# Leaf determinants on ScalarE, count steps laced beside them, and the last graphs' first products moved

## The chip, the core and the metric

The kernel runs on one core of a Trainium2 chip. The metric is the device time of the whole kernel in microseconds. All data is float32.

## What is computed

Two layers of a graph network run over 128 graphs of 120 nodes with 512 features. Both use the same matrix `adj`, and its Laplacian is diagonalized once (`U`). The reference, cut:

```python
degv = A.sum(axis=0) + A.sum(axis=1) - jnp.diagonal(A)
dinv = degv ** (-0.5)
Ln = dinv[:, None] * (jnp.diag(degv) - A) * dinv[None, :]
_, U = jnp.linalg.eigh(Ln)
agg = jnp.einsum('vn,bvd->bnd', U, features)
h = jax.nn.relu(agg @ W1 + b1)
x = h @ W2 + b2
# attention over pooled positions: g, theta, phi, softmax, wo, batch norm -> w_y
z = w_y + x
return jnp.einsum('nv,bvd->bnd', U, z) + z
# outside, for each of the two layers:
h = jnp.maximum(_layernorm(x), 0.0)
x = x + gnn(h, adj, weights of the layer)
```

## The kernel before

The program has four stages, one behind the other.

1. **Tridiagonal form** (to about 493 us). 118 Householder steps on the 120x120 matrix. Beside them ScalarE, TensorE and GpSimd do the first products of layer 0 for graphs 0 to 110 (`BESIDE` = 111): mean, squares, centring, transposition, product with `W1`, and scaling by the inverse standard deviation; the result goes to `hw_dram`.
2. **Eigenvalues and leaf vectors** (about 494 to 1131 us), in which the change lies.
3. Vectors of the whole matrix, signs and weights (to about 1177 us).
4. **The main stage**: 256 layer steps, pipelined, to the end at 3441.5 us.

Stage 2 laces two chains of small VectorE operations. The first is the **sweeps**: 30 QL sweeps over the eight 15x15 leaf matrices at once (tiles of 8 partitions, one leaf each). `sweep(k)` is a generator; every `yield from q(...)` issues a group of independent operations and makes the next group wait for them (semaphore `chainq`), and one such group is a **tick**. A sweep has 53 ticks (`QS`): 17 up to the scaled matrix `DE`, then 29 for the leading determinants `det[i]`, for i from 14 to 0, each from the one before (`de = DE[:, :, i] * det[i+1]`, L1203, then `det[i] = de - de`, L1205), then 7 for the new diagonal, and for `cs2`, whose square root ScalarE takes (`cosines`). In the determinants' ticks stand also the four groups of `turn(k-1)`, which applies the sweep before to the vectors `Zl` with values that TensorE spread (`spread`). GpSimd works in `beside(k)` from `leafside` to `leafsided`, and in `rotation(k)` behind the cosines.

The second is the **counts**: in six rounds Sturm sequences are evaluated at trial points, in four segments of 15 rows; `m(...)` is a count step with its semaphore `chainm`. A row has two steps: `u_b` (L1271) from TensorE's value in PSUM and the new `hist` (L1273), behind which `w_b` of the next row (L1264) is issued unwaited. ScalarE takes signs (`signs`, L694) and differences (`differ`, L699) of half a segment each, TensorE compares neighbours between them (L433, L434) and sums (L440). A round has 176 steps: 43 for the first segment (3 real, 10 empty, 30 real), 34 for each of the other three, 7 that join the halves, 18 empty ones, and 6 for the counts, the first of which waits for `counted` (L1300). A step that is empty issues nothing.

The order is given by `clock()`: it runs over the ticks and says on which of them a count step goes beside the sweep's group. All engines walk the same clock, so it also fixes where in ScalarE's and TensorE's queues signs, differences and products stand. Before, 1056 count steps lie evenly on 24 x 53 ticks: 44 in each sweep, 14 of them on the 17 ticks ahead of the determinants, 24 on the 29 of the determinants, 6 on the last 7. A round takes four sweeps. In the last six sweeps (24 to 29) the **pivots**, one chain of 478 VectorE steps, are spread evenly over the ticks, and graphs 111 to 127 have their first products there, three to a sweep, with places given by `beside_sweep`.

Of the kernel before, what the change touches and what calls it, by code (L numbers as in the profile page):

```python
# [40 lines left out]
ROUNDS = 6  # L41
# [43 lines left out]
def build(nc, ins, out):  # L85
# [3 lines left out]
    with ExitStack() as ctx:  # L89
# [70 lines left out]
        root, unit, de = sb("root", B, 1), sb("unit", B, 1), sb("de", B, 2, 2)  # L160
# [5 lines left out]
        for L in range(2):  # L166
# [28 lines left out]
            leafq1 leafr1 leafq2 leafr2 leafq3 leafr3 leafcs leafz leafend leafflag leafmore leafov leafside leafsided leafbc revin revout sidechain lnchain bnchain  # L195
# [17 lines left out]
        QS = 53  # L213
# [18 lines left out]

        def clock():
# [16 lines left out]
        def beside_sweep(k, g):  # L250

            for place, graph in enumerate(beside_sweeps(k)):
                if 0 <= g - (15 + 12 * place) < 13:
                    yield graph, g - (15 + 12 * place)
# [121 lines left out]
        def _(pe):  # L376
# [89 lines left out]
            for (k, g), (r, seg, i) in clock():  # L466
                if g == 8 and k:
                    spread(k - 1)
                for graph, stage in beside_sweep(k, g):
                    if stage == 3:  # L470
                        turned_over(graph)
                    elif stage == 7:
                        times_W1(graph, range(NC))
                if r is None:
                    continue
                n = SEGS * r + seg
                late = JOINTSTEPS if seg == SEGS else 0
                if seg == 0 and i in (-7, -6):
                    less_diagonal(r, 0, i + 7)
                if seg and i == 3 + late:  # L480
                    pe.wait_ge(S["signs"], n)
                    pe.wait_ge(S["agreed_half"], n)
                    neighbours(seg - 1, HALF, LEAF)
                if seg + 1 < SEGS and i in (7, 27):
                    less_diagonal(r, seg + 1, i // 20)
                if seg and i == (16 if seg < SEGS else 13 + late):
                    pe.wait_ge(S["agreed"], n)
                    counts(seg - 1, range(HALF, LEAF)).then_inc(S["counted"], 1)
                if seg < SEGS and i == 22:
# [128 lines left out]
        def _(act):  # L618
# [69 lines left out]

            def signs(r, seg, first, last, s_from, s_to):
# [11 lines left out]
            for (k, g), (r, seg, i) in clock():  # L701
# [6 lines left out]
                for graph, stage in beside_sweep(k, g):  # L708
                    if stage == 0:
                        mean(graph)  # L710
                    elif stage == 1:
                        squares(graph)
                    elif stage == 2:
                        centred(graph)
                    elif stage == 6:
                        turned(graph)
                    elif stage == 12:
                        scaled(graph)
# [21 lines left out]
            with act.If(some > 0):  # L740
                with act.Fori(0, MORE) as j:
                    shift_root(j + SWEEPS)
                    unit_root(j + SWEEPS)
                    cosines(j + SWEEPS)
# [66 lines left out]
        def _(pool):  # L811
# [82 lines left out]
            for k in range(SWEEPS):  # L894
                for g in beside_sweeps(k)[:1]:
                    inverse_std(g)
                beside(k)
                for g in beside_sweeps(k)[1:]:
# [36 lines left out]
        def _(dve):  # L935
# [164 lines left out]
            zero = [small, nots, csf, cs2, scos, ssin, DE, gA, gB, two2, pick, det2, Xe, Ye, snew, xw]  # L1100
# [49 lines left out]
            def sweep(k, turning=iter(())):  # L1150
# [428 lines left out]
```

## Time and profile before

| | |
|---|---|
| median of 3 runs | 3437.06 us (3435.44 to 3438.87) |
| the profiled execution | 3443.29 us, its span 3441.5 us |
| TensorE busy | 3026.2 us (88%) |
| VectorE busy | 2804.8 us (81%) |
| ScalarE busy | 1434.5 us (42%) |
| GpSimd busy | 761.3 us (22%) |

Shares over the whole span say little here, since the stages have different limits; the stretch from 494 to 1130 us is to be read by itself. In the rows further down an operation's name is the line of the kernel before; a time is that of its start from the span's start, then its duration. A number in brackets is idle time of the engine ahead of it, with what ended it.

### The profile page before, as it was taken

What the parts mean: (1) busy time and instruction counts of PE and PEld (TensorE: products, weight loads), DVE (VectorE), ACT (ScalarE), POOL (GpSimd) and SP (SyncE); (2) the same over time, 40 slices, a digit from 0 to 9 for tenths busy, and PEclk for the clock granted to TensorE, in tenths of its full rate; (3) what the DMA queues carried; (4) which work ended last, traced back from release to release, by engine and by line L of the source; (5) the groups of instructions that cost most, each with busy time, mean ns of one, the idle gap of its engine ahead of it and who ended that gap; (6) DMA issues with size and microseconds to landing.
All of it is one profiled execution on the core that took longest, in us unless ns stands there. A gap on an engine that the chain in (4) does not pass through costs nothing.

```text
span 3441.5 us, 51520 instructions
## 1 busy us (share of the span) xinstructions
PE 3026.2 (88%) x12398; PEld 2040.6 (59%) x12398; DVE 2804.8 (81%) x10477; ACT 1434.5 (42%) x4403; POOL 761.3 (22%) x2145
## 2 busy tenths in 40 slices
PE   5777966666644499999999999999999999999998
PEld 4666853333333366666666666666666666666665
DVE  6888679999999788877778778887778787888776
ACT  4777631111124144444444444444444444444443
POOL 1211113333333022221122221222112222222221
PEclk9999667776755699999999999999999999999999
DMA  3223210000001044444444444444444444444444
GB/s 102 84 85 85 73 40 1 1 1 1 1 15 43 30 136 151 150 155 151 152 151 150 155 152 151 153 150 153 153 151 152 150 152 154 151 153 152 147 151 139
DMA packets 408990, 385.71 MB, mean 112 GB/s; under 512 B 34367, under 2 KB 329347, under 8 KB 408691
## 3 DMA queue, kind: packets, MB, share of 16 engines
q1 hardware_dynamic: 408691, 382.41, 35.9%
q8 instruction: 104, 1.70, 0.2%
q14 instruction: 195, 1.60, 0.1%
HBM read 208.74 MB, written 173.54 MB: 111 GB/s over the span
## 4 chain that ended last, share of the span: by engine, by line
PE 70%; DVE 22%; ACT 4%; issue 3%; DMA 0%; SPq 0%; DVEq 0%; ACTq 0%; POOL 0%; POOLq 0%
PE ps_f L610 14%; PE ps_e L566 6%; PE ps_c L587 6%; PE ps_u L603 6%; PE ps_a L577 6%; PE ps_u L604 6%; PE ps_u L584 6%; PE ps_h L572 3%; PE ps_w L597 3%; PE ps_h L592 3%; PE ps_a L557 2%; PE ps_f L393 2%; DVE sb_hist L1273 1%; DVE sb_w_b L1264 1%; PE ps_f L400 1%
## 5 line engine op out<-in xcount | busy, mean ns | idle before, releaser
L1521 DVE STREAM_TRANSPOSE sb_turned_p<-sb_prob 128x512 f32<-128x512 f32 x512 | 549.1, 1113 | 47.7 <-POOL sb_prob L928 19.6
L610 PEld LDWEIGHTS ps_f<-sb_key,sb_x 121*128 121x128 f32 x2048 | 516.5, 323 | 93.9 <-issue 62.3
L772 ACT ACTIVATE sb_prob<-ps_f,sb_nmax 128x256 f32<-128x256 f32 x1024 | 474.7, 471 | 132.1 <-DVE sb_nmax L1553 132.1
L610 PE MATMUL ps_f<-sb_key,sb_x 121*128 121x256 f32 x2048 | 515.7, 395 | 0.4 <-ACT sb_key L801 0.3
L928 POOL TENSOR_TENSOR sb_prob<-sb_prob,sb_rinv 128x512 f32<-128x512 f32 x256 | 267.6, 1045 | 847.2 <-DVE sb_rinv L1531 847.2
L1553 DVE TENSOR_REDUCE sb_nmax<-ps_f 128x4 f32<-128x1024 f32 x256 | 313.4, 1224 | 75.7 <-PE ps_f L610 62.5
L1516 DVE TENSOR_REDUCE sb_phi<-ps_a 128x256 f32<-128x512 f32 x256 | 177.0, 692 | 155.2 <-PE ps_a L577 140.4
L781 ACT ACTIVATE sb_h<-ps_h,sb_b 128x120 f32<-128x120 f32 x256 | 92.5, 361 | 503.3 <-PE ps_h L562 459.2
L584 PE MATMUL ps_u<-sb_x,sb_UTI 120*120 120x512 f32 x512 | 263.2, 595 | 5.5 <-DVE sb_xs L1548 5.5
L1535 DVE TENSOR_TENSOR sb_x<-ps_c,sb_b 120x512 f32<-120x512 f32 x256 | 177.1, 692 | 109.0 <-PE ps_c L587 98.1
L566 PE MATMUL ps_e<-sb_x,sb_gT 121*128 121x512 f32 x512 | 264.5, 599 | 0.4 <-DVE sb_x L1535 0.4
L603 PE MATMUL ps_u<-sb_probT,sb_val 128*120 128x512 f32 x512 | 262.8, 595 | 1.2 <-DMA sb_probT<-prob_dram 1.2
L587 PE MATMUL ps_c<-sb_W,sb_h 128*120 128x512 f32 x512 | 262.8, 594 | 0.5 <-ACT sb_h L781 0.5
L577 PE MATMUL ps_a<-sb_x,sb_pT 121*128 121x512 f32 x512 | 261.8, 593 | 0.0
L604 PE MATMUL ps_u<-sb_probT,sb_val 128*120 128x512 f32 x512 | 261.4, 592 | 0.0
L914 POOL TENSOR_TENSOR sb_ln<-sb_mv,sb_lneps 120x1 f32<-120x1 f32 x128 | 24.5, 192 | 959.7 <-DVE sb_mv L1505 959.7
L801 ACT ACTIVATE sb_key<-ps_h 121x256 f32<-121x256 f32 x256 | 98.4, 385 | 285.1 <-PE ps_h L592 285.1
L400 PE MATMUL ps_f<-sb_W,sb_aggT 128*120 128x128 f32 x1024 | 201.4, 333 | 11.2 <-ACT sb_aggT L646 11.2
L772 ACT ACTIVATION_READ_ACCUMULATOR sb_prob<-ps_f,sb_nmax 128x1 f32 x1024 | 206.1, 201 | 0.0
L786 ACT ACTIVATE sb_aggT<-ps_a 128x480 f32<-128x480 f32 x128 | 73.1, 571 | 301.9 <-PE ps_a L557 301.9
L1516 DVE TENSOR_REDUCE sb_gp<-ps_e 128x256 f32<-128x512 f32 x256 | 175.7, 686 | 8.9 <-PE ps_e L566 1.8
L1548 DVE SCALAR_TENSOR_TENSOR sb_xs<-ps_u,sb_ushift,sb_xs 120x512 f32<-120x512 f32 x256 | 174.3, 681 | 8.9 <-PE ps_u L604 8.9
(476 smaller groups left out, 5990.6 us busy)
## 6 DMA issues: line engine op xcount, KB each, us to landing
prob_dram<-sb_turned_p SPq DMA_DIRECT2D x256, 512.0 KB, 3.0
sb_probT<-prob_dram SPq DMA_DIRECT2D x1024, 128.0 KB, 3.0
sb_xs<-in_x_dram SPq DMA_DIRECT2D x256, 240.0 KB, 3.3
out_dram<-sb_xs SPq DMA_DIRECT2D x128, 240.0 KB, 3.4
hw_dram<-sb_hwo SPq DMA_DIRECT2D x128, 60.0 KB, 1.6
sb_hw<-hw_dram SPq DMA_DIRECT2D x128, 60.0 KB, 2.6
sb_W<-in_L_gnn_W_dram SPq DMA_DIRECT2D x4, 256.0 KB
sb_b<-in_L_gnn_b_dram SPq DMA_DIRECT2D x2, 240.0 KB
```

The source lines that it names most:

```text
L566: mm(b_e[0:HID, :], w[layer(Y)]["gT"][:, :], x2[0:N + 1, Y % XB, :], start=True, stop=True).then_inc(S["gpp"], 1)
L577: mm(b_a[0:HID, :], w[layer(Y)]["pT"][:, :], x2[0:N + 1, Y % XB, :], start=True, stop=True).then_inc(S["phip"], 1)
L584: mm(b_u[0:N, :], UTI[:, :], x2[0:N, V % XB, :], start=True, stop=False)
L587: mm(b_c[0:N, :], h1[:, X % 2, :], w[layer(X)]["W2"][:, :], start=True, stop=True).then_inc(S["x2p"], 1)
L603: mm(b_u[0:N, :], val[:, V % 4, 0:N], probT[:, V % 2, 0, :], start=False, stop=False)
L604: mm(b_u[0:N, :], val[:, V % 4, N:2 * N], probT[:, V % 2, 1, :], start=False, stop=True).then_inc(S["out"], 1)
L610: last = mm(b_f[:, c * NPOOL:(c + 1) * NPOOL], x2[0:N + 1, Y % XB, c::ROWCH], key[:, Y % 2, :], start=True, stop=True)
L772: e = A(prob[:, Z % 2, c, :], b_f[:, c * NPOOL:(c + 1) * NPOOL], ACT.Exp, bias=nmax[:, Z % 2, c:c + 1], accum_out=rsum[:, Z % 2, c:c + 1])
L928: P.tensor_tensor(prob[:, Z % 2, :, 0:128], prob[:, Z % 2, :, 0:128], rinv[:, Z % 2, :].unsqueeze(2).to_broadcast([128, ROWCH, 128]), ALU. ...
L1516: reduce(t_pool[:, Y % 2, :], pairs(bank), AX.X, ALU.max).then_inc(S[s_to], 1)
L1521: V.transpose(turned_p[:, Z % 2, 4 * half:4 * half + 4, :].rearrange("p f (x c) -> p f c x", c=ROWCH), prob[:, Z % 2, :, half * 128:(half ...
L1553: reduce(nmax[:, Y % 2, :], b_f[:, :].rearrange("p (k m) -> p k m", m=NPOOL), AX.X, ALU.max, negate=True).then_inc(S["nmax"], 1)
```

## The change

The determinants go to ScalarE. `neg_e` is the negative of `DE[:, 1]`; then each level is two instructions, `det[i] = DE[0, i] * det[i+1] + neg_t` and `neg_t = neg_e[i] * det[i+1]`, and the next level waits for both (`detchain`). The chain begins with `leafside` and ends with `leafdet`, for which VectorE waits ahead of L1225, in front of the last seven groups.

A sweep has 61 ticks: 18 ahead of the determinants, 36 (`DET_TICKS`) in which the sweep issues nothing on VectorE but the four groups of `turn`, and 7 behind. A count step goes on each of the 36 ticks, and 8 more on the other 25 (`counts_go_on`), so 44 to a sweep as before. Pivot steps stay spread evenly. On ScalarE one level stands on every second tick from tick 18 on. Graphs 111 to 127 move to the first three sweeps of each round, one to a sweep: mean, squares and centring at tick 54, transposition and the product with `W1` on TensorE at ticks 2 and 18 of the next sweep, the copy at 16 and the scaling at 54.

```diff
-        QS = 53
+        QS, BEFORE_DET, AFTER_DET = 61, 18, 7
...
+        def counts_go_on(g):
+
+            if BEFORE_DET <= g < BEFORE_DET + DET_TICKS:
+                return True
+            at, others = g if g < BEFORE_DET else g - DET_TICKS, BEFORE_DET + AFTER_DET
+            return (at + 1) * OTHER_STEPS // others > at * OTHER_STEPS // others
+
...
-                yield divmod(t, QS), next(steps) if (t + 1) * MS // TICKS > t * MS // TICKS else (None, None, None)
+                yield divmod(t, QS), next(steps) if counts_go_on(t % QS) else (None, None, None)
...
-            first = BESIDE + 3 * (k - ROUNDS * SWEEPS_ROUND)
-            return [g for g in range(first, first + 3) if BESIDE <= g < GRAPHS]
...
+            first = BESIDE + k - k // SWEEPS_ROUND
+            return [first] if k >= 0 and k % SWEEPS_ROUND < SWEEPS_ROUND - 1 and first < GRAPHS else []
...
+            LAST = n15 - 1
+
+            def determinant(k, i):
+
+                if i == LAST:
+                    act.sem_clear(S["detchain"])
+                    act.wait_ge(S["leafside"], k + 1)
+                    A(neg_e[:, :], DE[:, 1, 0:n15], ACT.Copy, scale=-1.0).then_inc(S["detchain"], 1)
+                act.wait_ge(S["detchain"], 2 * (LAST - i) + 1)
+                if i:
+                    A(det[:, i:i + 1], DE[:, 0, i:i + 1], ACT.Identity, scale=det[:, i + 1:i + 2],
+                      bias=neg_t[:, 1 - i % 2:2 - i % 2]).then_inc(S["detchain"], 1)
+                    A(neg_t[:, i % 2:i % 2 + 1], neg_e[:, i:i + 1], ACT.Copy, scale=det[:, i + 1:i + 2]).then_inc(S["detchain"], 1)
+                else:
+                    A(det[:, 0:1], DE[:, 0, 0:1], ACT.Identity, scale=det[:, 1:2], bias=neg_t[:, 1:2]).then_inc(S["leafdet"], 1)
...
+                elif BEFORE_DET <= g < BEFORE_DET + 2 * n15 and (g - BEFORE_DET) % 2 == 0:
+                    determinant(k, LAST - (g - BEFORE_DET) // 2)
+                for graph in beside_sweeps(k - 1):
+                    if g == BEFORE_DET - 2:
+                        turned(graph)
+                    elif g == QS - AFTER_DET:
+                        scaled(graph)
+                for graph in beside_sweeps(k):
+                    if g == QS - AFTER_DET:
                         mean(graph)
-                    elif stage == 1:
                         squares(graph)
-                    elif stage == 2:
                         centred(graph)
...
-                for i in range(LAST, -1, -1):
-
-                    if i == LAST:
-                        yield from q(copy(det[:, LAST:n15], Dscl[:, LAST:n15]), copy(de[:, i % 2, 1:2], Es[:, LAST:n15]),
-                                     V.reciprocal(C(11), C(11)), where(dbase[:, :], inwin2[:, :], dprev[:, :]))
-                        dve.sem_inc(S["leafside"], 1)
-                    else:
-                        yield from q(TT(de[:, i % 2, :], DE[:, :, i], det[:, i + 1:i + 2].to_broadcast([B, 2]), ALU.mult),
-                                     *(next(turning, ()) if i < LAST - 4 else ()))
-                        yield from q(TT(det[:, i:i + 1], de[:, i % 2, 0:1], de[:, 1 - i % 2, 1:2], ALU.subtract))
-
+                yield from q(V.reciprocal(C(11), C(11)), where(dbase[:, :], inwin2[:, :], dprev[:, :]))
+                dve.sem_inc(S["leafside"], 1)
+                for idle in range(DET_TICKS):
+                    yield from q(*(next(turning, ()) if idle >= 8 else ()))
+                dve.wait_ge(S["leafdet"], k + 1)
                 dve.wait_ge(S["leafsided"], k + 1)
```

VectorE at the start of the determinants of sweep 9, before:

```order
L1193 TENSOR_SCALAR sb_qc<-sb_qc 8x1
L1271 TENSOR_TENSOR sb_u_b<-ps_c,sb_hist 120x64
L1199 COPY sb_det<-sb_DE 8x1
L1199 COPY sb_de<-sb_DE 8x1
L1200 RECIPROCAL sb_qc<-sb_qc 8x1
L1112 COPY_PREDICATED sb_q_dbase<-sb_q_inwin,sb_q_dprev 8x15
L1203 TENSOR_TENSOR sb_de<-sb_DE,sb_det 8x2
L1273 TENSOR_TENSOR sb_hist<-sb_w_b,sb_u_b 120x64
L1264 TENSOR_TENSOR sb_w_b<-sb_hist,sb_lessf 120x64
L1205 TENSOR_TENSOR sb_det<-sb_de 8x1
```

and now (L1288, L1290 and L1281 are the old L1271, L1273 and L1264):

```order
L1216 TENSOR_SCALAR sb_qc<-sb_qc 8x1
L1219 RECIPROCAL sb_qc<-sb_qc 8x1
L1135 COPY_PREDICATED sb_q_dbase<-sb_q_inwin,sb_q_dprev 8x15
L1288 TENSOR_TENSOR sb_u_b<-ps_c,sb_hist 120x64
L1290 TENSOR_TENSOR sb_hist<-sb_w_b,sb_u_b 120x64
L1281 TENSOR_TENSOR sb_w_b<-sb_hist,sb_lessf 120x64
```

The determinant steps between the two steps of a row are gone; rows follow each other with nothing of the sweep between them.

ScalarE from the end of sweep 2's queue to the end of sweep 3, the last of a round, before (L682 and L687 are the roots of the shift and of the unit, L677 the cosines):

```order
L694 ACTIVATE sb_sgn_b<-sb_hist 120x9x48
L682 ACTIVATE sb_root<-sb_qc,sb_picked 8x1
L699 ACTIVATE sb_chg<-ps_f 120x8x48
L687 ACTIVATE sb_unit<-sb_qc 8x1
L694 ACTIVATE sb_sgn_b<-sb_hist 120x7x48
L699 ACTIVATE sb_chg<-ps_f 120x7x48
L677 ACTIVATE sb_csr<-sb_cs 8x30
```

and now, from the first difference of the same sweep to its last signs, twelve rows of levels between them cut to the last two (L721, L716: the old L699, L694):

```order
L721 ACTIVATE sb_chg<-ps_f 120x8x48
...
L705 ACTIVATE sb_det<-sb_DE,sb_neg_t,sb_det 8x1
L707 ACTIVATE sb_neg_t<-sb_neg_e,sb_det 8x1
L716 ACTIVATE sb_sgn_b<-sb_hist 120x7x48
L705 ACTIVATE sb_det<-sb_DE,sb_neg_t,sb_det 8x1
L707 ACTIVATE sb_neg_t<-sb_neg_e,sb_det 8x1
```

The last signs of a round stand behind nine levels of the chain, and the last difference behind four more.

## Rows read from the trace of the kernel before

**Rows 1.** Windows: busy time of each engine in two stretches, granted clock, DMA

```profile
core 0: us, PE busy (x) PEld busy (x) DVE busy (x) ACT busy (x) POOL busy (x), PEclk, DMA share, GB/s
494.00:991.00 497.00, 333.47 (x1150) 193.61 (x1150) 462.94 (x4241) 69.02 (x168) 164.60 (x885) 0.72 0.00 1
991.00:1130.00 139.00, 57.46 (x218) 44.80 (x218) 130.15 (x1231) 54.30 (x137) 53.00 (x260) 0.50 0.15 41
```

**Rows 2.** Timeline of VectorE, sweeps 8 to 11: start us, duration us, engine, line

```profile
660.09 0.16 DVE L1152 TENSOR_TENSOR sb_q_t<-sb_W 8x14 f32<-8x14 f32 x1
...
667.56 0.14 DVE L1199 COPY sb_det<-sb_DE 8x1 f32<-8x1 f32 x1
...
680.26 0.18 DVE L1152 TENSOR_TENSOR sb_q_t<-sb_W 8x14 f32<-8x14 f32 x1
...
688.62 0.13 DVE L1199 COPY sb_det<-sb_DE 8x1 f32<-8x1 f32 x1
...
698.11 0.16 DVE L1208 TENSOR_TENSOR sb_det<-sb_det 8x16 f32<-8x16 f32 x1
...
702.00 0.16 DVE L1152 TENSOR_TENSOR sb_q_t<-sb_W 8x14 f32<-8x14 f32 x1
...
722.47 0.16 DVE L1152 TENSOR_TENSOR sb_q_t<-sb_W 8x14 f32<-8x14 f32 x1
...
742.88 0.16 DVE L1152 TENSOR_TENSOR sb_q_t<-sb_W 8x14 f32<-8x14 f32 x1
```

**Rows 3.** Timeline of VectorE in sweep 23, where no count step stands beside

```profile
983.24 0.15 DVE L1203 TENSOR_TENSOR sb_de<-sb_DE,sb_det 8x2 f32<-8x2 f32 x1
983.42 0.15 DVE L1205 TENSOR_TENSOR sb_det<-sb_de 8x1 f32<-8x1 f32 x1
```

**Rows 4.** Groups by form, VectorE, 502 to 993 us: busy us, mean ns, idle before

```profile
L1273 DVE TENSOR_TENSOR sb_hist<-sb_w_b,sb_u_b 120x64 f32<-120x64 f32 x270 | 58.9, 218 | 0.2 <-issue 0.2
...
L1271 DVE TENSOR_TENSOR sb_u_b<-ps_a,sb_hist 120x64 f32<-120x64 f32 x96 | 19.6, 205 | 0.0
```

**Rows 5.** Groups by form, ScalarE, whole span

```profile
L758 ACT ACTIVATE sb_h<-sb_xs,sb_ln 120x512 f32<-120x512 f32 x128 | 104.2, 814 | 55.6 <-POOL sb_ln L920 55.6
L639 ACT ACTIVATE sb_h<-sb_xs,sb_negm 120x512 f32<-120x512 f32 x128 | 90.8, 709 | 0.0
...
L624 ACT ACTIVATE sb_prob<-sb_xs 120x512 f32<-120x512 f32 x128 | 79.5, 621 | 0.0
...
L682 ACT ACTIVATE sb_root<-sb_qc,sb_picked 8x1 f32<-8x1 f32 x30 | 8.8, 293 | 125.4 <-DVEq L1172 125.4
```

**Rows 6.** Timeline of ScalarE in the Householder stage, two independent instructions

```profile
302.07 0.71 ACT L639 ACTIVATE sb_h<-sb_xs,sb_negm 120x512 f32<-120x512 f32 x1
302.68 0.71 ACT L631 ACTIVATE sb_prob<-sb_xs,sb_negm 120x512 f32<-120x512 f32 x1
```

**Rows 7.** Timeline in sweeps 10 and 11: signs, differences, signs, first reduction of counts

```profile
707.47 0.68 ACT L694 ACTIVATE sb_sgn_b<-sb_hist 120x576 f32<-120x576 f32 x1 [1.18 <-DVEq L1276]
...
712.01 0.60 ACT L699 ACTIVATE sb_chg<-ps_f 120x512 f32<-120x512 f32 x1 [3.73 <-PE ps_f L434]
...
732.42 0.48 ACT L694 ACTIVATE sb_sgn_b<-sb_hist 120x336 f32<-120x336 f32 x1 [3.91 <-DVEq L1291]
...
739.16 0.36 DVE L1300 TENSOR_REDUCE sb_cnt<-ps_w 120x48 f32<-120x192 f32 x1 [1.67 <-PE ps_w L440]
```

**Rows 8.** Timeline of VectorE: sweep 25, and two steps at the pivots' end

```profile
1018.04 0.16 DVE L1152 TENSOR_TENSOR sb_q_t<-sb_W 8x14 f32<-8x14 f32 x1
...
1026.54 0.13 DVE L1199 COPY sb_det<-sb_DE 8x1 f32<-8x1 f32 x1
...
1036.00 0.16 DVE L1208 TENSOR_TENSOR sb_det<-sb_det 8x16 f32<-8x16 f32 x1
...
1040.13 0.16 DVE L1152 TENSOR_TENSOR sb_q_t<-sb_W 8x14 f32<-8x14 f32 x1
...
1128.51 0.17 DVE L1362 TENSOR_SCALAR sb_fs<-sb_ft 120x8 f32<-120x8 f32 x1
1128.72 0.20 DVE L1363 RECIPROCAL sb_fr<-sb_fs 120x8 f32<-120x8 f32 x1
```

More of the change, by code:

```diff
@@ L159, in build @@
         undone, undone_int = sb("undone", B, 1), ctx.enter_context(nc.sbuf_tensor("sb_undone_int", [B, 1], I32))
-        root, unit, de = sb("root", B, 1), sb("unit", B, 1), sb("de", B, 2, 2)
+        root, unit = sb("root", B, 1), sb("unit", B, 1)
+        neg_e, neg_t = sb("neg_e", B, n15), sb("neg_t", B, 2)
         cs2, csr, csf = sb("cs2", B, 2, n15), sb("csr", B, 2, n15), sb("csf", B, 3, n15)
@@ L194, in build @@
             diagin diagrow vecs vecsT bars barsrow vecsT_sb overlap passin passout final finalT finalT_sb spectrum basis nsq nrt
-            leafq1 leafr1 leafq2 leafr2 leafq3 leafr3 leafcs leafz leafend leafflag leafmore leafov leafside leafsided leafbc revin revout sidechain lnchain bnchain
+            leafq1 leafr1 leafq2 leafr2 leafq3 leafr3 leafcs leafz leafend leafflag leafmore leafov leafside leafdet detchain leafsided leafbc revin revout sidechain lnchain bnchain
             bnscale woscaled wT wready
@@ L231, in round_steps @@
                         yield r, seg, i
+        DET_TICKS = QS - BEFORE_DET - AFTER_DET
+        OTHER_STEPS = MS // (ROUNDS * SWEEPS_ROUND) - DET_TICKS
+        assert MS == ROUNDS * SWEEPS_ROUND * (DET_TICKS + OTHER_STEPS) and OTHER_STEPS > 0
+        def counts_go_on(g):
[3 more added lines that the diff above has]
+            return (at + 1) * OTHER_STEPS // others > at * OTHER_STEPS // others
         def clock():
@@ L468, in _ @@
                     spread(k - 1)
-                for graph, stage in beside_sweep(k, g):
-                    if stage == 3:
+                for graph in beside_sweeps(k - 1):
+                    if g == 2:
                         turned_over(graph)
-                    elif stage == 7:
+                    elif g == BEFORE_DET:
                         times_W1(graph, range(NC))
@@ L707, in _ @@
                     unit_root(k)
-                for graph, stage in beside_sweep(k, g):
-                    if stage == 0:
+                elif BEFORE_DET <= g < BEFORE_DET + 2 * n15 and (g - BEFORE_DET) % 2 == 0:
+                    determinant(k, LAST - (g - BEFORE_DET) // 2)
+                for graph in beside_sweeps(k - 1):
+                    if g == BEFORE_DET - 2:
[4 more added lines that the diff above has]
+                    if g == QS - AFTER_DET:
                         mean(graph)
-                    elif stage == 1:
                         squares(graph)
-                    elif stage == 2:
                         centred(graph)
[L715 to L718, printed above, removed]
                 if r is None:
@@ L743, in _ @@
                     unit_root(j + SWEEPS)
+                    for i in range(LAST, -1, -1):
+                        determinant(j + SWEEPS, i)
                     cosines(j + SWEEPS)
@@ L894, in _ @@
             for k in range(SWEEPS):
-                for g in beside_sweeps(k)[:1]:
-                    inverse_std(g)
                 beside(k)
-                for g in beside_sweeps(k)[1:]:
+                for g in beside_sweeps(k):
                     inverse_std(g)
@@ L1099, in _ @@
             then(STT(Zl[:, :], eye2[:, 1], revs[:, :], eye2[:, 0], ALU.mult, ALU.add))
-            zero = [small, nots, csf, cs2, scos, ssin, DE, gA, gB, two2, pick, det2, Xe, Ye, snew, xw]
+            zero = [neg_t, small, nots, csf, cs2, scos, ssin, DE, gA, gB, two2, pick, det2, Xe, Ye, snew, xw]
             then(*[V.memset(t[(slice(None),) * len(t.shape)], 0.0) for t in zero],
```

4 lines of the change are left out of this document (removed).

## The prediction, made before the change was run

> **What bounds the kernel now.** I read the stretch in which the sweeps run, by windows, first: in the 497 us of the counting sweeps VectorE is busy 462.9 us, ScalarE 69.0 and GpSimd 164.6; in the six pivot sweeps (139 us) VectorE is busy 130.2 [rows 1]. VectorE sets the time of the sweeps, and nothing else in the kernel is edited, except that work of graphs 111 to 127 moves inside this stretch. So the question is only how long a sweep gets. The timeline of VectorE gives that: the start of a sweep is L1152, of its determinants L1199, of what follows them L1208 [rows 2]. Four sweeps make one counting round; sweeps 8 to 11 take 20.17, 21.74, 20.47 and 20.41 us, 82.8 us together. Sweep 9 is 8.36 us ahead of the determinants, 9.49 us of determinants, 3.89 us behind them. Sweep 8 needs 7.47 us for its first part.
>
> **Prices on VectorE.** (1) A lone dependent step costs its duration plus the wait for its flag: 983.24 to 983.42 is 0.18 us for an operation of 0.15, so 0.035 for the wait [rows 3]. (2) A count step laced beside sweep steps is nearly free: sweep 9 has 14 of them in its first part, sweep 8 has 3 (it starts a round, whose next ten steps are empty), and the difference is 0.89 us, so 0.08 us a step [rows 2]. (3) A count step alone is not: a pair (L1271 0.205 us, L1273 0.218 us, each with 0.035 of wait) is 0.49 us, its L1264 fitting in the shadow [rows 4]. The change takes 30 determinant instructions per sweep off VectorE and so takes away the very work that filled these waits: of 44 count steps per sweep 36 now stand alone in the determinants' window, 8 beside the other 25 groups.
>
> By these prices, the parts outside the window: the first part keeps 5 count steps (7.47 + 2 x 0.08 = 7.63 us; 7.47 in a round's first sweep), the last part 3 instead of 6 (3.89 less 0.24, 3.63 us). VectorE's own need in the window of a full sweep is 16 pairs x 0.49 + 4 steps that begin a segment (four dependent, wider operations, 1.3 at a third more than L1273 with its wait, an estimate) + 0.36 for the group that now opens it + 0.2 for the vectors' turn = 9.7 us. The 0.36 is an estimate by (1): a slot of 0.07, an operation of 0.15 with its wait of 0.035, and 0.1 until another engine starts on leafside.
>
> **Price of the chain on ScalarE.** It is not in this trace, so I build it. The same 120x512 form costs 0.621 us with constants, 0.709 with a bias operand and 0.814 with bias and scale; an 8x1 one with one operand costs 0.293 [rows 5]. So det, with both, is 0.293 + 0.105 = 0.40; neg_t, with one, 0.30; neg_e, with none, 0.20. An instruction starts 0.10 us before the one ahead ends (302.07 + 0.71, next at 302.68) [rows 6]. det[i] waits for both results of the level before, so a level is 0.30 + 0.30 + 0.035 = **0.63 us**, where VectorE spent two laced ticks. Bounds: 0.34 (operands free: 0.10 + 0.20 + 0.035) and 0.73 (no overlap). I take 0.63, since each piece has its row. The window on ScalarE, undisturbed: 0.36 + 0.24 (neg_e) + 14 x 0.63 + 0.44 (last det and its flag) = 9.9 us. VectorE waits for it at leafdet, with everything behind it queued.
>
> But ScalarE's queue also holds the counts' sign and difference steps, in places fixed by the tick, and each delays every level behind it. They cost 0.68 and 0.60 us, less 0.10 of overlap [rows 7].
> - First sweep of a round: one sign step ahead of the last level: 9.9 + 0.6 = 10.5. Sum 7.47 + 10.5 + 3.63 = 21.6, before 20.2: **+1.4**. (VectorE itself would need 7.4 in this window.)
> - Second: three of them, 1.5 us: 11.4. Between the signs and their differences TensorE works: 707.47 to 712.01 is 4.5 us, 0.7 of it the signs [rows 7], while five levels and the signs give only 3.7 us of cover, so up to 0.8 us more; I take half: 11.8. Sum 7.63 + 11.8 + 3.63 = 23.0, before 21.7: **+1.3**.
> - Third: likewise three: 11.8. Sum 23.1, before 20.5: **+2.6**.
> - Fourth: here the round's count ends. The eighteen empty steps, on which the old clock spent some 22 ticks of sweep work, now lie in the window, where an empty tick costs nothing. The chain signs, neighbours, differences, counts, reduction takes 6.74 us (732.42 to 739.16) [rows 7]. VectorE has the joined values 3.7 us into the window, but the signs stand behind nine levels and one difference on ScalarE: 0.60 + 9 x 0.63 + 0.37 = 6.6 us. Reduction at 13.4, three count steps alone behind it, 1.1: 14.5. Sum 7.63 + 14.5 + 3.63 = 25.8, before 20.4: **+5.4**.
>
> A round: +10.7, less 0.1 of rounding; six rounds **+64 us**. What I cost at nothing: GpSimd's side work, at most 164.6 / 24 = 6.9 us a sweep [rows 1], which a longer window hides better than now; the turn of the vectors, which VectorE fills waits with.
>
> **Pivot sweeps.** Before 22.1 us (8.50, 9.46, 4.13) [rows 8]. 478 pivot steps over 366 ticks put 47 in the window; alone a step costs 0.21 us (1128.51 to 1128.72) [rows 8]: 9.9 + 0.36 = 10.3, above ScalarE's 9.9. First part 8.4 and last 4.1: 22.7, +0.6, six times: **+3 us**.
>
> **Moved graphs.** Mean, squares, centring and scaling now stand on ScalarE at tick 54 of three counting sweeps in four, about 2.4 us ahead of cosines (three passes at 0.6 to 0.7 less overlap [rows 5], the rest an estimate). Cosines' input comes some 3.4 us behind leafdet, and the next result that VectorE wants from ScalarE (root) is wanted some 8.5 us behind it (3.63 and two thirds of 7.47); in a first sweep the difference step at tick 53 adds TensorE's 3.8 us, and ScalarE is still free by about 6. GpSimd's rotation gets its input late but is wanted only 8 ticks into the next window. On SyncE's queue the 17 reloads and stores come earlier; their places end long before the main stage. So nothing, in either direction; if that cover fails it is the 8.5 us that is passed, and each us over it comes 17 times.
>
> Sum: +67 us on the profiled execution, 3443.3 to 3510. The median of the shown runs is 6 us below the profiled one, so **3504 us**.
>
> **Rivals.**
> A. *ScalarE's chain is short enough and VectorE sets the window.* For a level up to about 0.5 us. With a chain that costs nothing the windows are 7.4, 9.7, 9.7 and 3.8 + 6.74 + 1.15 = 11.7: sweeps of 18.5, 21.0, 21.0 and 23.0, +0.7 a round, +4 with all six and +3 for the pivots: 3444. At 0.5 us the fourth sweep still has +4.3 and the total is about 3462. For it: only that no chained tiny pair is in the trace; against it: what the pieces cost [rows 5, 6].
> B. *Faster: VectorE's instruction slots are all that counts, waits cost nothing.* Then 30 instructions at some 0.08 us leave each sweep, 2.4 us x 30 sweeps: 3365. It decides if an unlaced count step costs no more than a laced one and ScalarE keeps pace. Against it: the lone steps at 0.18 us a piece [rows 3], and 9.9 us of ScalarE chain.
> The Trainium skill, page "VectorE: DVE Perf Modes", section "The DRAIN you can't avoid", says that the next operation waits for the pipe to empty whatever the semaphores, which cost nothing extra; by that rule lacing hides nothing and fewer operations is all gain, which is this rival. The trace disagrees: a laced count step costs 0.08 us there, a fraction of its duration of 0.2 [rows 2, 4].
> C. *Worse:* no overlap of the chain's pairs (0.73 us a level: 51 levels a round, +5 a round) and the full TensorE waits: 3540.
> D. *TensorE's clock stays high.* The stretch has a granted clock of 0.72 [rows 1]; with graph products between, neighbours and counts at the end of a round may run at the high level, some 2.6 us less in each fourth sweep and no wait in the others: 3483. Within my case.
>
> **Numbers.** My case, with D, 3470 to 3530: 0.77. A, 3444 to 3470: 0.11, of which half within 0.2%, when D adds to it. C, above 3530: 0.09. B: 0.03. What a measurement of this kernel can tell from no change is about 0.2%, 7 us. Slower 0.92, same 0.05, faster 0.03. Range 3458 to 3530.
>
> **What would show it.** ScalarE det and neg_t rows near 0.40 and 0.30 us and a new det every 0.63; VectorE idle ahead of L1225, on ScalarE's last det, some 1.5 to 3 us in the first three sweeps of a round; the reduction of counts in the fourth waiting some 8 us for TensorE, its signs starting about 6.6 us into the window; count pairs 0.49 apart; pivot sweeps near 22.7 us; the main stage as long as before. Levels at 0.5 or less, or sweeps of about 21 us, make me wrong; a shorter sweep than 20 shows B.

## The result, and the profile after

The changed kernel takes 3525.8 us (median of 4 runs, 3517.8 to 3527.8), the kernel before beside it 3437.6 us: **2.5% slower**, ratio 1.0253, 95% interval 1.0235 to 1.0271. The prediction was 3504 us, within 3458 to 3530. The profiled executions are 84.5 us apart (3527.8 and 3443.3); +67 was forecast for that difference.

Busy time of each engine in the counting sweeps and in the pivot sweeps, answering to [rows 1]:

```profile
core 0: us, PE busy (x) PEld busy (x) DVE busy (x) ACT busy (x) POOL busy (x), PEclk, DMA share, GB/s
494.00:1064.00 570.00, 376.32 (x1356) 233.10 (x1356) 452.17 (x3516) 310.29 (x1007) 170.33 (x922) 0.72 0.04 11
1064.00:1213.00 149.00, 3.74 (x12) 2.82 (x12) 121.95 (x1035) 55.85 (x198) 38.52 (x222) 0.50 0.00 1
```

From the first sweep's start to the start of the first pivot sweep the counting sweeps last 571.2 us where they lasted 500.8 (495.3 to 996.1; the window of [rows 1] ends 5 us before the last of them does). VectorE has 720 instructions fewer in them, the 30 of each sweep, and yet only 13 us less of busy time (453.2 and 466.5); it goes from 93% busy to 79%. Of the 118 us in which it is not busy, 48 are a wait for the counts (below); most of the rest stands between instructions, in gaps of about 0.1 us that the profile does not list as idle. From the first sweep's start to the last sweep's L1225 (the old L1208) it is 713.8 us, before 629.2: 84.6 us, the whole difference. The stage ahead of it is 1.6 us shorter and what follows 1.5 us longer.

The timeline of VectorE shows where. L1175 starts a sweep, L1219 opens the determinants' window, L1225 closes it (before: L1152, L1199, L1208 of [rows 2]):

```profile
689.98 0.15 DVE L1219 RECIPROCAL sb_qc<-sb_qc 8x1 f32<-8x1 f32 x1
700.28 0.16 DVE L1225 TENSOR_TENSOR sb_det<-sb_det 8x16 f32<-8x16 f32 x1
703.84 0.15 DVE L1175 TENSOR_TENSOR sb_q_t<-sb_W 8x14 f32<-8x14 f32 x1
711.69 0.15 DVE L1219 RECIPROCAL sb_qc<-sb_qc 8x1 f32<-8x1 f32 x1
724.38 0.16 DVE L1225 TENSOR_TENSOR sb_det<-sb_det 8x16 f32<-8x16 f32 x1
728.05 0.16 DVE L1175 TENSOR_TENSOR sb_q_t<-sb_W 8x14 f32<-8x14 f32 x1
735.62 0.15 DVE L1219 RECIPROCAL sb_qc<-sb_qc 8x1 f32<-8x1 f32 x1
748.15 0.16 DVE L1225 TENSOR_TENSOR sb_det<-sb_det 8x16 f32<-8x16 f32 x1
751.82 0.16 DVE L1175 TENSOR_TENSOR sb_q_t<-sb_W 8x14 f32<-8x14 f32 x1
```

The windows of sweeps 8 to 11 are 10.3, 12.7, 12.5 and 14.2 us, those before 8.8, 9.5, 8.7 and 7.0. The parts outside are 10.8 to 11.5 us (forecast 11.1 to 11.3).

ScalarE's chain, at the start of sweep 9's window, from its timeline:

```profile
712.00 0.21 ACT L702 ACTIVATE sb_neg_e<-sb_DE 8x15 f32<-8x15 f32 x1 [1.65 <-DVEq L1220]
712.25 0.39 ACT L705 ACTIVATE sb_det<-sb_DE,sb_neg_t,sb_det 8x1 f32<-8x1 f32 x1
712.54 0.28 ACT L707 ACTIVATE sb_neg_t<-sb_neg_e,sb_det 8x1 f32<-8x1 f32 x1
712.86 0.39 ACT L705 ACTIVATE sb_det<-sb_DE,sb_neg_t,sb_det 8x1 f32<-8x1 f32 x1
...
720.22 0.39 ACT L705 ACTIVATE sb_det<-sb_DE,sb_neg_t,sb_det 8x1 f32<-8x1 f32 x1
720.51 0.28 ACT L707 ACTIVATE sb_neg_t<-sb_neg_e,sb_det 8x1 f32<-8x1 f32 x1
721.77 0.60 ACT L721 ACTIVATE sb_chg<-ps_f 120x512 f32<-120x512 f32 x1 [0.98 <-PE ps_f L440]
722.26 0.37 ACT L705 ACTIVATE sb_det<-sb_DE,sb_neg_t,sb_det 8x1 f32<-8x1 f32 x1
722.54 0.28 ACT L707 ACTIVATE sb_neg_t<-sb_neg_e,sb_det 8x1 f32<-8x1 f32 x1
722.85 0.39 ACT L709 ACTIVATE sb_det<-sb_DE,sb_neg_t,sb_det 8x1 f32<-8x1 f32 x1
```

A level is 0.60 to 0.61 us, det 0.39 and neg_t 0.28 (forecast 0.63, 0.40, 0.30). A difference or sign step between levels adds 0.30 or 0.45 us to the level that it delays, less than the 0.5 to 0.6 forecast, and one difference waits 0.98 us for TensorE, where 0.4 was forecast. These misses about cancel: the last determinant is ready at 723.24, 11.6 us into the window (forecast 11.8). But VectorE comes to L1225 only at 724.38, and it has nothing left to wait for there. This is all the idle time ahead of that line in 30 sweeps, from the view of the line:

```profile
its engine sat idle before it (us, times) until:
  issue: 0.3, 1
```

So in the changed kernel the last determinant is always ready before VectorE asks for it, and VectorE's own steps set the window. In the fourth sweep of a round a wait for the counts is among them (below). What VectorE does in sweep 9's window, at the same place in its timeline (L1288, L1290, L1281 are the old L1271, L1273, L1264):

```profile
712.06 0.23 DVE L1288 TENSOR_TENSOR sb_u_b<-ps_c,sb_hist 120x64 f32<-120x64 f32 x1
712.39 0.23 DVE L1290 TENSOR_TENSOR sb_hist<-sb_w_b,sb_u_b 120x64 f32<-120x64 f32 x1
712.53 0.22 DVE L1281 TENSOR_TENSOR sb_w_b<-sb_hist,sb_lessf 120x64 f32<-120x64 f32 x1
712.72 0.23 DVE L1288 TENSOR_TENSOR sb_u_b<-ps_c,sb_hist 120x64 f32<-120x64 f32 x1
```

A pair of count steps takes 0.66 us, not 0.49: both steps start 0.33 us after the one before, with a duration of 0.23. In the pivot sweeps it is the same:

```profile
1106.11 0.17 DVE L1379 TENSOR_SCALAR sb_fs<-sb_ft 120x8 f32<-120x8 f32 x1
1106.38 0.20 DVE L1376 RECIPROCAL sb_fr<-sb_fs 120x8 f32<-120x8 f32 x1
1106.69 0.17 DVE L1377 TENSOR_TENSOR sb_ft<-sb_fr,sb_fe 120x8 f32<-120x8 f32 x1
1106.96 0.17 DVE L1378 TENSOR_TENSOR sb_ft<-sb_ft,sb_fa 120x8 f32<-120x8 f32 x1
1107.16 0.17 DVE L1379 TENSOR_SCALAR sb_fs<-sb_ft 120x8 f32<-120x8 f32 x1
```

Of these four steps one follows the step before it by 0.20 us (forecast 0.21), the others by 0.27 to 0.31. A look at what VectorE's own queue (DVEq) does by itself, apart from the engine's operations, shows what the others have: L1161 is the count steps' wait for `chainm`, L1370 the pivots' for `chain`. The same lines have no such row in the kernel before.

```profile
L1161 DVEq EVENT_SEMAPHORE  x520: 21/21/21, 502.1 to 1056.5; - x174
...
L1370 DVEq EVENT_SEMAPHORE  x180: 21/21/21, 1073.2 to 1207.3; - x180
```

The code gives the reason. A tick in which the sweep issues nothing is `yield from q()` with no operation; `q` still waits for `chainq`, on a value long reached. The wait falls on the next VectorE instruction, which is a count or pivot step and has a wait of its own. The theory to be tested: with two waits on one instruction the first becomes a queue instruction of its own, and this is what delays the step. All 700 such rows lie in the determinants' windows: 27 in sweep 9, for its 36 lone steps, and 30 in a pivot window, for about 48.

Last, the end of a round, sweep 11, answering to [rows 7]:

```profile
759.26 0.15 DVE L1219 RECIPROCAL sb_qc<-sb_qc 8x1 f32<-8x1 f32 x1
...
765.37 0.47 ACT L716 ACTIVATE sb_sgn_b<-sb_hist 120x336 f32<-120x336 f32 x1
768.52 0.45 ACT L721 ACTIVATE sb_chg<-ps_f 120x336 f32<-120x336 f32 x1 [0.41 <-PE ps_f L440]
769.45 0.39 ACT L709 ACTIVATE sb_det<-sb_DE,sb_neg_t,sb_det 8x1 f32<-8x1 f32 x1
772.19 0.36 DVE L1317 TENSOR_REDUCE sb_cnt<-ps_w 120x48 f32<-120x192 f32 x1 [8.10 <-PE ps_w L446]
773.48 0.16 DVE L1225 TENSOR_TENSOR sb_det<-sb_det 8x16 f32<-8x16 f32 x1
```

The last signs start 6.1 us into the window (forecast 6.6), the reduction follows 6.8 us later after 8.1 us of waiting (forecast some 8), where it waited 1.67 [rows 7]. In these 6.8 us TensorE's granted clock is 0.50, its lower level of 1.2 GHz, as it was before between the same two steps (732.42 to 739.16).

### The profile page after: what moved, and what is told of

Same layout as the page of the kernel before. It is cut to its first block, busy times and chain, and to the rows that moved or that the text cites. A ratio compares the mean times of both kernels' runs of the same rounds, so it can differ in the third digit from the quotient of the medians.

```text
span 3526.0 us, 52353 instructions
## 1 busy us (share of the span) xinstructions
PE 3016.9 (86%) x12398; PEld 2037.6 (58%) x12398; DVE 2786.7 (79%) x9578; ACT 1677.0 (48%) x5303; POOL 752.7 (21%) x2145
## 4 chain that ended last, share of the span: by engine, by line
PE 64%; DVE 5%; issue 1%; ACT 0%; DVEq 0%; POOL 0%; ACTq 0%; POOLq 0%
PE ps_f L616 13%; PE ps_e L572 6%; PE ps_u L590 6%; PE ps_c L593 6%; PE ps_u L609 6%; PE ps_u L610 6%; PE ps_a L583 6%; PE ps_h L578 3%; PE ps_w L603 3%; PE ps_h L598 3%; PE ps_a L563 1%; PE ps_h L568 1%; PE ps_h L587 1%; DVE sb_fr L1376 1%; DVE sb_fs L1379 0%
## 5 line engine op out<-in xcount | busy, mean ns | idle before, releaser
L937 POOL TENSOR_TENSOR sb_ln<-sb_mv,sb_lneps 120x1 f32<-120x1 f32 x128 | 24.5, 192 | 959.7 <-DVE sb_mv L1522 959.7
L406 PEld LDWEIGHTS ps_f<-sb_W,sb_aggT 128*120 128x120 f32 x1024 | 158.6, 221 | 57.9 <-ACT sb_aggT L652 57.9
```

Source lines behind the costliest of these rows:

```text
L406: last = mm(b_f[0:N, bank(g):bank(g) + HID], aggT[:, g % 2, c * N:(c + 1) * N], w[0]["W1"][:, c, :], start=(c == 0), stop=(c == NC - 1))
```

## The experiments

All ratios are to the kernel before on the same chip, 3439.3 to 3440.3 us. The changed kernel was measured beside a kernel before of 3437.6, so a difference between an experiment and it is uncertain by 2 to 3 us; the stretches show the same differences from one trace each. This table has the starts of VectorE's sweeps 8 to 11 apart, a pivot sweep (mean of 24 to 28), and the stretch from the first sweep's start to the last L1225 or its like, all worked out from the timelines, in us.

| kernel | 8 | 9 | 10 | 11 | pivot sweep | stretch | time |
|---|---|---|---|---|---|---|---|
| before | 20.2 | 21.7 | 20.5 | 20.4 | 22.1 | 629.2 | 3439–3440 |
| predicted | 21.6 | 23.0 | 23.1 | 25.8 | 22.7 | | 3504 |
| changed | 21.1 | 24.2 | 23.8 | 25.2 | 24.5 | 713.8 | 3525.8 |
| one more wait | 22.4 | 25.6 | 25.0 | 25.4 | 25.3 | 740.8 | 3553.4 |
| longer chain | 22.0 | 24.3 | 23.8 | 26.0 | 24.5 | 724.7 | 3536.2 |
| no empty wait | 20.7 | 23.2 | 23.2 | 25.0 | 22.1 | 682.5 | 3493.1 |
| no empty wait, free chain | 19.1 | 22.8 | 22.5 | 24.1 | 22.1 | 662.2 | |
| no empty wait, even | 21.0 | 22.5 | 22.0 | 23.0 | 22.1 | 664.8 | 3473.8 |
| the same, counts early | 21.6 | 23.2 | 21.8 | 20.6 | 22.1 | 653.2 | 3462.7 |
| before, dense rule alone | 20.4 | 22.4 | 20.8 | 21.8 | 22.1 | 642.2 | 3452.7 |
| before, counts early | 21.3 | 21.9 | 20.3 | 17.8 | 22.0 | 621.0 | 3433.3 |

**The empty ticks' wait taken away.**

```diff
                 yield
-                dve.wait_ge(S["chainq"], nq[0])
+                if group:
+                    dve.wait_ge(S["chainq"], nq[0])
```

> The changed kernel, but a tick on which the sweep issues nothing no longer waits for chainq again. Theory (W): in the determinants' window each count or pivot step carries two waits, the first of which (chainm or chain) becomes an instruction of its own in VectorE's queue, and that is what puts 0.07 us on every lone step. Then pairs go from 0.65 to 0.50 us, the pivot sweeps' window from 12.6 to about 10.3 us (-14 us in all), and in the second and third sweeps of a round ScalarE's last determinant decides instead of VectorE (12.7 to 11.6 and 12.5 to 11.9 us); first and fourth sweeps stay. About 3501 us, still slower than before by 64. Rival (L): lone 120-row steps simply take longer, or ScalarE's traffic in SBUF slows them: pairs stay 0.65, 3526 us.

Measured: 3493.1 us (3491.3 to 3495.3), ratio 1.0157 (1.0140 to 1.0174), 33 us less than the changed kernel (31 in the stretch). The rows of the split waits are gone, and the pair falls to 0.53 us, though ScalarE's chain runs beside it as before, which rules out the rival:

```profile
702.66 0.22 DVE L1289 TENSOR_TENSOR sb_u_b<-ps_c,sb_hist 120x64 f32<-120x64 f32 x1
702.91 0.23 DVE L1291 TENSOR_TENSOR sb_hist<-sb_w_b,sb_u_b 120x64 f32<-120x64 f32 x1
703.05 0.22 DVE L1282 TENSOR_TENSOR sb_w_b<-sb_hist,sb_lessf 120x64 f32<-120x64 f32 x1
703.19 0.22 DVE L1289 TENSOR_TENSOR sb_u_b<-ps_c,sb_hist 120x64 f32<-120x64 f32 x1
```

Pivot windows are 10.3 to 10.5 us, as predicted. Now VectorE does wait for the chain, in 15 of the 18 sweeps that are first, second or third in a round, and not in the fourth ones or the pivot sweeps:

```profile
its engine sat idle before it (us, times) until:
  ACT sb_det L709: 17.0, 15
```

The windows of sweeps 8 to 11 are 9.9, 11.4, 12.0 and 14.0 us. The time is 8 us below the one expected, mostly since the first sweep's window fell by 0.4 us where none was expected. So the wait of an empty tick is worth 33 us of the loss, and with it gone the kernel is close to the one that the prediction describes.

**One more wait on every empty tick**, on a semaphore long past its value.

```diff
                 dve.wait_ge(S["chainq"], nq[0])
+                if not group:
+                    dve.wait_ge(S["ones"], 1)
```

> The changed kernel with one more wait that is long satisfied (ones) on each empty tick, so three waits on each lone step. Theory (W): the price is per wait; another 0.05 to 0.07 us a step, 36 steps: +2 to +2.5 us in the pivot sweeps and in the second and third sweeps of a round, +1 in the first (ScalarE's chain covers the rest), 0 in the fourth, where VectorE waits for the counts: 3560 to 3577 us. If only the unsatisfied first wait matters (the further ones cost their 21 ns): about +17, 3543. Rival (L): nothing, 3526.

Measured: 3553.4 us (3546.5 to 3555.2), ratio 1.0324 (1.0305 to 1.0343): +27.6 us over the changed kernel, between the two values expected. The pair is now 0.71 to 0.72 us:

```profile
720.17 0.23 DVE L1290 TENSOR_TENSOR sb_u_b<-ps_c,sb_hist 120x64 f32<-120x64 f32 x1
720.52 0.23 DVE L1292 TENSOR_TENSOR sb_hist<-sb_w_b,sb_u_b 120x64 f32<-120x64 f32 x1
720.67 0.22 DVE L1283 TENSOR_TENSOR sb_w_b<-sb_hist,sb_lessf 120x64 f32<-120x64 f32 x1
720.88 0.23 DVE L1290 TENSOR_TENSOR sb_u_b<-ps_c,sb_hist 120x64 f32<-120x64 f32 x1
```

So the second wait on an instruction costs 0.065 us a step (0.66 against 0.53 for two steps), the third 0.025 to 0.03, although the added ones are satisfied long before.

**ScalarE's chain made longer** in the changed kernel: who sets its window?

```diff
                       bias=neg_t[:, 1 - i % 2:2 - i % 2]).then_inc(S["detchain"], 1)
+                    A(spare[:, :], neg_e[:, i:i + 1], ACT.Copy)
                     A(neg_t[:, i % 2:i % 2 + 1], neg_e[:, i:i + 1], ACT.Copy, scale=det[:, i + 1:i + 2]).then_inc(S["detchain"], 1)
```

> The changed kernel (3525.8 us) with one more small ScalarE instruction in each of the 14 levels, between det and neg_t, on which nothing waits. A row of 8x1 without scale takes 0.21 us there with 0.1 of it overlapped, so a level should grow by 0.1 to 0.2 us, the window on ScalarE by 1.4 to 2.8 us. Theory V (in the changed kernel ScalarE sets the window only in a round's first and fourth sweep; in the second, the third and the pivot sweeps VectorE does, with about 1.1 us and 3 us in hand on ScalarE): first sweep +1.4 to +2.8, second and third +0.3 to +1.7 each, fourth +0.9 to +1.8 (nine levels ahead of the last signs), pivot sweeps 0. With 0.15 per level 5.5 us a round: 3559 us (3543 to 3572). Theory S, by the prediction (ScalarE sets every counting window, and the pivot windows are longer by what ScalarE then has over VectorE): 7.7 us a round and 2 us in each pivot sweep: 3585 us, with pivot windows of 15 us where they were 13.

Measured: 3536.2 us (3529.1 to 3539.9), ratio 1.0276 (1.0260 to 1.0291), +10.4, which is below the expected range. The instruction costs less than its price in the expectation: a level grows by about 0.09 us (det at 695.97 and 696.66), 1.3 us a window.

```profile
695.97 0.39 ACT L705 ACTIVATE sb_det<-sb_DE,sb_neg_t,sb_det 8x1 f32<-8x1 f32 x1
696.26 0.18 ACT L707 ACTIVATE sb_spare<-sb_neg_e 8x1 f32<-8x1 f32 x1
696.35 0.28 ACT L708 ACTIVATE sb_neg_t<-sb_neg_e,sb_det 8x1 f32<-8x1 f32 x1
696.66 0.39 ACT L705 ACTIVATE sb_det<-sb_DE,sb_neg_t,sb_det 8x1 f32<-8x1 f32 x1
```

By place it is theory V, apart from the first sweep: second and third sweeps up to +0.1, pivot sweeps 0, fourth +0.8 (nine levels ahead of the last signs). The first sweep grows by 0.9, not by 1.3: there too ScalarE had some 0.4 us in hand (its chain is done 9.85 us into a window of 10.3), so in the changed kernel the chain decides only where the count's signs queue behind it.

**The graphs' new places alone**, on the kernel before (`beside_sweeps` and its users, as in the diff of the change).

> The kernel before with only the graphs moved: graphs 111 to 127 one to a sweep in the first three sweeps of each round, at ticks 46 (mean, squares, centring, scaling), 16 (copy), 2 and 17 (TensorE). The determinants stay on VectorE. My reading of the moved graphs costed them at nothing: 3437 us within 3. If TensorE's or ScalarE's queue is late for the counts: +1 us for each of 17 sweeps, 3450 or more. If the graph products keep TensorE's clock up at a round's end: 3430 or less.

Measured: 3440.7 us (3436.9 to 3443.6, 10 runs), ratio 1.0003 (0.9994 to 1.0013). The move costs and gains nothing there, as predicted for the changed kernel.

**The dense rule alone**, on the kernel before: a count step on each of the 29 ticks of the determinants, which stay on VectorE (`counts_go_on` with 17 and 7 ticks around them).

> The kernel before (3439.9 us) with nothing but the changed kernel's rule for the count steps: one on each of the 29 ticks of the determinants, 15 on the other 24 ticks. The determinants stay on VectorE, 53 ticks, so every one of these steps still has sweep work beside it. Theory (steps are dear only where nothing stands beside them, the rule itself costs little): 44 laced steps a sweep as before, first part about 0.3 us shorter, window about 0.4 longer, last part 0.1 shorter; at a round's end some 19 ticks instead of 22 between the joined values and the reduction, so its wait grows from 1.7 to about 2.5 us, 0.8 us a round: 3445 us (3439 to 3450). Rival (the dense rule in itself costs what the changed kernel loses, by the round's end standing wrong in the queues): 3465 or more.

Measured: 3452.7 us (3452.0 to 3460.5), ratio 1.0047 (1.0032 to 1.0062): +12 us, above the expected range, far from the rival. The wait ahead of the reduction is 8.4 us of it, from the waits of VectorE, first before and then here:

```profile
DVE sb_cnt L1300 <- PE ps_w L440: 10.2, 6, 1.9
```

```profile
DVE sb_cnt L1311 <- PE ps_w L451: 18.6, 6, 3.1
```

**Even spread.** The kernel without the empty wait, with the count steps spread over the 61 ticks by the old rule: 26 instead of 36 steps in the window, 18 instead of 8 beside other groups.

```diff
-                yield divmod(t, QS), next(steps) if counts_go_on(t % QS) else (None, None, None)
+                yield divmod(t, QS), next(steps) if (t + 1) * MS // TICKS > t * MS // TICKS else (None, None, None)
```

> The changed kernel without the empty ticks' wait (3493.1 us), and the count steps spread evenly over the 61 ticks, as the kernel before spreads them over 53, in place of one on each tick of the determinants' window. So 26 instead of 36 of the 44 stand in the window and 18 instead of 8 beside other groups. Theory (unlaced steps are dear, and the round's last signs stand too deep in ScalarE's queue): first part of a sweep 8.3 us (7.4 in the first of a round), window set by ScalarE's chain with the sign and difference steps in it, 9.9 to 10.8 us, last part 3.75. In the fourth sweep the last signs stand behind about five levels instead of nine: 3.7 + 6.7 us to the reduction, at the window's end, so its window is 10.5 to 11 instead of 14.0. A round of about 90 instead of 92.1 us: 3481 us (3470 to 3486). Rival (where a count step stands makes no difference, VectorE's instructions and their number set the time): 3493.

Measured: 3473.8 us (3471.5 to 3478.8), ratio 1.0106 (1.0091 to 1.0122), 19 us less than with the dense rule and within the expected range. Every counting window is now the chain's, 9.85 to 10.2 us, and VectorE waits in all 24 counting sweeps:

```profile
DVE sb_det L1226 <- ACT sb_det L709: 81.0, 24, 7.0
```

**The levels made independent.** The kernel without the empty wait, each level reading only `DE` and `neg_e`.

```diff
-                act.wait_ge(S["detchain"], 2 * (LAST - i) + 1)
+                act.wait_ge(S["detchain"], 1)
...
-                    A(det[:, i:i + 1], DE[:, 0, i:i + 1], ACT.Identity, scale=det[:, i + 1:i + 2],
-                      bias=neg_t[:, 1 - i % 2:2 - i % 2]).then_inc(S["detchain"], 1)
+                    A(det[:, i:i + 1], DE[:, 0, i:i + 1], ACT.Identity, scale=DE[:, 1, i:i + 1],
+                      bias=neg_e[:, i:i + 1]).then_inc(S["detchain"], 1)
```

> The changed kernel without the empty ticks' wait (3493.1 us), with ScalarE's 28 instructions of the levels made independent: each reads DE and neg_e alone, none waits for the one before, and what follows them on VectorE reads a tile of ones in place of the determinants (the results are not the reference's; the number of instructions on every engine and the waits for leafside and leafdet stay). This prices the dependence and shows what VectorE itself needs. A level would be 0.285 + 0.18 = 0.47 us instead of 0.60, the window on ScalarE about 7.6 us. Theory: then VectorE sets all windows but the fourth: first about 7.6 instead of 9.9, second 11.0 instead of 11.4, third 10.7 instead of 12.0, fourth 12.8 instead of 14.0, pivots unchanged at 10.4. 5.2 us a round: 3462 us (3455 to 3470), still above the kernel before. If instead the time lies in the waits for leafside and leafdet or in ScalarE's issue, it stays near 3485 to 3493. If VectorE needs only the 9.7 us of the prediction in the second and third window: 3450.

The total, 4121.9 us, says nothing: with wrong determinants the leaves do not converge, and the kernel's loop for such leaves ran 30 more sweeps. The first 30 sweeps can be read: their stretch is 662.2 us, 20.3 less than with the chain, where 31 was expected. The first sweep's window is 8.3 us (expected 7.6), the second 10.9 (11.0), the fourth 13.1 (12.8); the third stays at 11.2 with 0.6 of waiting for ScalarE, whose queue still holds the signs and differences. So a chain without dependence would return 20 us, and 33 of the loss would stay. In the second sweep VectorE never waits for ScalarE, so the 10.9 us are its own need for 36 steps with hardly anything beside them; in the changed kernel the same window is 12.7, and 27 second waits at 0.065 us are 1.8 us, the difference.

**Counts early, on the kernel before:** a round's first 170 steps on its first 170 ticks, the last six on its last six, so that nothing waits for the counts.

```diff
+        def counts_go_on(t):
+
+            ticks, steps = SWEEPS_ROUND * QS, MS // ROUNDS
+            at = t % ticks
+            return at < steps - LAST_STEPS or at >= ticks - LAST_STEPS
```

> The kernel before with one edit in the clock: a count step on each of the first 170 ticks of a round's 212, none on the next 36, and the last 6 steps on the last 6 ticks. VectorE issues the same instructions. The reduction of the counts waits 1.66 us for TensorE at each round's end before, six times; with 54 ticks instead of 22 between the joined values and the reduction that wait goes: 3427 us. Rival: the lacing is worth more where it is even, or signs and differences, now ten ticks apart instead of twelve, make VectorE wait elsewhere: 3437 or more.

Measured: 3433.3 us (3427.2 to 3439.2, 10 runs), ratio 0.9983 (0.9973 to 0.9992). The wait for the counts, 10.2 us, is gone from the trace. Of the 10 us expected from it 6 came (8 in the stretch): with the steps denser the first sweep of a round grows by 1.1 us and the last shrinks by 2.6. This beats both kernels by a little.

**Both small edits** on the kernel before:

> The kernel before with both of the small edits tried by themselves: a round's count steps on its first 170 ticks and its last six steps on its last six ticks (3433.3 us alone), and the changed kernel's places for graphs 111 to 127 (3440.7 alone, no difference). Determinants stay on VectorE, 53 ticks. If the two add up: 3434 us, ratio to before 0.9985. With the count steps' wait gone the moved graphs' instructions of ScalarE could delay signs or differences of a denser clock: then up to 3440. Faster than 3430 would mean that the pivot sweeps gain from the graphs' leaving them once ScalarE matters there, for which nothing speaks.

Measured: 3433.2 us (3424.8 to 3438.0, 11 runs), ratio 0.9981 (0.9972 to 0.9990), the same as without the graphs' move.

**Early counts with the chain on ScalarE**, spread over the first 200 ticks of a round's 244: the best placing I found for the change.

> The even kernel with the chain on ScalarE (3473.8 us) with the count steps of a round early: 170 of them spread over its first 200 ticks, the last six on its last six ticks. This is the best placing I can find for determinants on ScalarE. Theory (a sweep cannot be shorter than first part 7.3 to 8.4, window 9.85 by ScalarE's chain, last part 3.6 to 3.9): the wait of 1.2 us ahead of the reduction goes, 31 instead of 26 steps stand in a window, about 8.2 us of VectorE's need, still under 9.85; the first sweep of a round 21.1, second 22.6, third 22.2, fourth 21.5 to 22: 87.5 us a round instead of 88.5: 3467 us (3463 to 3472), still 0.8% above the kernel before. Rival (with the counts out of the way ScalarE's chain hides wholly, sweeps fall to about 20 us as VectorE has 30 instructions fewer): 3440 or less.

Measured: 3462.7 us (3462.1 to 3465.5), ratio 1.0072 (1.0056 to 1.0089), just below the expected range. The last sweep of a round falls to 20.6 us, the others stay at 21.6 to 22.5 (23.2 in one), and VectorE waits 72 us for the last determinants:

```profile
DVE sb_det L1233 <- ACT sb_det L716: 72.0, 24, 8.2
```

## Why the prediction was right, and where it was wrong

The direction is right, and three of its pieces measured near the forecast: a level 0.61 us for 0.63, ScalarE's window in a second sweep 11.6 for 11.8, the reduction in the fourth 12.9 us into the window for 13.4. The graphs' move at nothing held in a run of its own on the kernel before. That the total of 3525.8 us lies in the range, 4 us under its upper end, is in part luck: without the split wait, which the prediction did not have, the kernel takes 3493, 11 us less than forecast, and the wait put 33 on top. The first sweep is luck too: its window of 10.3 us matches the 10.5 forecast for ScalarE's chain, but VectorE set it, and the chain needs 9.85.

**The step that failed** is "a count step alone": the pair at 0.49 us, and with it the pivot step at 0.21 and the sentence that an empty tick costs nothing. It was priced with one wait per step, from [rows 3, 4, 8], and in the changed kernel most such steps have two. The pair measures 0.66: 0.13 of the 0.17 above the forecast are the second waits, and the other 0.04 stay without them (0.53), since the durations of [rows 4], 0.205 and 0.218 us, are those of laced steps and a lone step takes 0.23. Over 16 pairs that makes VectorE's need 12.7 us where 9.7 was forecast (2.7 by the pairs, most of the rest by the steps that begin a segment), and 12.4 to 13.0 instead of 10.3 in a pivot window. This turned the order of the two engines round: the prediction has ScalarE as the bound of the first three sweeps with VectorE idle for 1.5 to 3 us, and it never waits for the chain there. The pivot sweeps came to +14 us (142.6 us where there were 128.5, from the first one's start to the last L1225) for +3, the counting sweeps to +70 for +64. It could have been seen ahead of time: most lone steps carry two waits in the built program's order, and the prediction looked at which instructions stand there, not at what they wait for.

**Rival A** has the right engine at the wrong price. VectorE does set the window, but by a need of 10.3, 12.7 and 12.5 us, not by one of 7.4 and 9.7, so nothing comes of its 3444. The free chain shows about what its premise would have given: some 20 us less than 3493, with the empty ticks' wait gone as well.

**Rival B** (fewer instructions is all gain) is refuted by the trace and by the two runs on the wait: 720 instructions fewer in the counting sweeps and 70 us more, and a satisfied wait that costs 33 us when it is there and 28 more when doubled. The Trainium skill, page "VectorE: DVE Perf Modes", section "The DRAIN you can't avoid", says of copies chained with and without semaphores that "the semaphore costs nothing extra here". No run here takes the one wait off a dependent step. For a second wait on the same instruction the runs decide: 0.065 us a step.

**Rival C** is out with levels of 0.61 us; TensorE's wait in the second sweep, 0.98 us, was above its upper bound of 0.8, hidden by VectorE. The third sweep of that round has two such waits, 1.30 and 0.39, hidden as well. **D** did not occur: between the last signs and the reduction the granted clock is 0.50 and the time 6.8 us, before 0.50 and 6.7; over all counting sweeps the clock is 0.72, as before.

The loss in the steps of the experiments, taken away one after another: 33 us are the empty ticks' wait, 19 the dense rule under the chain (lone steps and the round's end; alone on the kernel before it costs 12), 11 the late counts, 7 of them their wait, and 22 remain even with the best placing. In the stretch these are 31, 18, 12 and 24, and add up to the 84.6. In another order the shares could differ. Of these four the last is the idea itself: first part 7.1 to 8.2 us, chain 9.4 to 10.4 (11.1 in one), last part 3.6 to 4.3. The likely reason is that the 30 instructions that it takes off VectorE had been filling waits at a fraction of their duration. Against the kernel before with its counts early as well it is 29 us. That the remainder is all the chain's was not tried apart; no run shortened it with correct values.

## What to carry to other kernels

An operation laced into another chain's waits costs a fraction of its duration, so moving it to an idle engine frees little, and takes away the cover of what stays: price the chain that is left alone, and the handover, before the instructions that go. Read also what each instruction waits for in the changed order: a wait that an empty step leaves behind falls on the next real instruction. And where a queue is shared, count how many links of the new chain stand ahead of the old consumer.

## What the hardware showed that I had not expected

Two waits on one VectorE instruction are split: the first appears as a queue instruction of 21 ns, yet the dependent step starts 0.065 us later (pair 0.66 against 0.53); a third adds some 0.025 to 0.03 us (pair 0.71 to 0.72), and those queue rows then last up to 50 ns. A small step of 120x64 took 0.23 us alone, where laced ones took 0.205 to 0.218 [rows 4]. On ScalarE a small independent instruction put between the two of a level added only 0.09 us to it, though it takes 0.18.
